# A capacity search in fewer operations, slot ranks computed inside the attention, and filler matmuls in the attention's prologue

## The edit

- The search works on numbers and not on bit patterns: the weight's 30 bits are cut in two halves of 15 that float32 holds exactly. A step is one comparison on a table laid out by expert, a sum, the doubling of the trial value and one update; 30 steps are made in place of 32. The conversion costs five operations before the first step and two in the middle.
- The ranks and slots are no longer computed at the end of the projection. They are computed in units 0 to 2 of the attention: five tallies on TensorE, their copies on ScalarE, two scans on VectorE, all the rest on GpSimd.
- The 64 sends follow one a step from step 32 of the 192 steps on; none is left in the prologue or in the last row.
- VectorE zeroes the idle rows of one stack only (4 fills for 8), ScalarE those of two (8 for 4), and the first unit waits for its own alone.
- TensorE runs 24 filler matmuls at the start of the attention block and one after each row tile of the prologue.
- Semaphore increments that nothing waited for are gone.

```diff
-        TRIALSTEPS = 5
-        TRIALS = 2 * B * MC
-        assert TRIALS >= BITS
+        FILLS = 4 + E
+        HALF_BITS = BITS // 2
+        assert BITS == 2 * HALF_BITS and BITS <= 2 * B * MC
...
-                        pe.wait_ge(trial_done, PRIME + n * MC + m + 1)
-                        nc.tensor.matmul(counted[:, :], ones[:, :], count[:, :], start=True, stop=True).then_inc(count_done, 1)
+                        if n * MC + m < BITS:
+                            pe.wait_ge(trial_done, PRIME + n * MC + m + 1)
+                            nc.tensor.matmul(counted[:, :], ones[:, :], count[:, :], start=True, stop=True).then_inc(count_done, 1)
...
+                link(nc.vector.tensor_tensor(g.gate[:, :, :], by_expert(gate), by_expert(pick), ALU.add))
+
+                def flat(t):
+                    return t[:, :, :].rearrange("p a b -> p (a b)")
+
+                def as_experts(t):
+                    return flat(t).rearrange("p (e t) -> p e t", e=E)
+
+                word, high, low = pick, left, prob
+                link(nc.vector.tensor_scalar(flat(word).bitcast(I32), flat(g.gate).bitcast(I32), HALF_BITS, None, ALU.arith_shift_right))
+                link(nc.vector.tensor_copy(flat(high), flat(word).bitcast(I32)))
+                link(nc.vector.tensor_scalar(flat(word).bitcast(I32), flat(g.gate).bitcast(I32), (1 << HALF_BITS) - 1, None, ALU.bitwise_and))
+                link(nc.vector.tensor_copy(flat(low), flat(word).bitcast(I32)))
+                link(nc.vector.tensor_scalar(flat(low), flat(low), float(1 << HALF_BITS - 1), None, ALU.add))
...
+                def count_trial(r):
+
+                    values = as_experts(high) if r < HALF_BITS else g.gate[:, :, :]
+                    if r % HALF_BITS == 0:
+                        mark(nc.vector.memset(trial[:, :], 0.5))
+                    mark(nc.vector.scalar_tensor_tensor(out=over[:, :, :], in0=values, scalar=2.0 ** (r % HALF_BITS - HALF_BITS),
+                                                        in1=over_tiles(trial), op0=ALU.mult, op1=ALU.is_ge))
                     with nc.allow_low_precision("counts of at most NT are exact in bfloat16"):
                         nc.vector.tensor_reduce(count[:, :], over[:, :, :], AX.X, ALU.add).then_inc(trial_done, 1)
+                    mark(nc.vector.tensor_scalar(grown[:, :], trial[:, :], 2.0, -0.5, ALU.mult, ALU.add))
+
+                def settle(r):
+
+                    dve.wait_ge(count_done, PRIME + r + 1)
+                    mark(nc.vector.scalar_tensor_tensor(out=trial[:, :], in0=counted[:, :], scalar=float(CAP), in1=grown[:, :],
+                                                        op0=ALU.is_ge, op1=ALU.add))
+                    if r == HALF_BITS - 1:
+                        mark(nc.vector.tensor_tensor(as_experts(high), as_experts(high), over_tiles(trial), ALU.subtract))
+                        mark(nc.vector.scalar_tensor_tensor(out=flat(g.gate), in0=flat(high), scalar=float(1 << HALF_BITS),
+                                                            in1=flat(low), op0=ALU.mult, op1=ALU.add))
+                    if r == BITS - 1:
+                        nc.vector.tensor_scalar(g.limit[:, :], trial[:, :], 0.5, None, ALU.subtract)
+                    else:
+                        count_trial(r + 1)
...
-                        dve.wait_ge(count_done, PRIME + n * MC + m + 1)
-                        nc.vector.scalar_tensor_tensor(out=grow[:, :], in0=counted[:, :], scalar=float(CAP), in1=bit[:, :],
-                                                       op0=ALU.is_ge, op1=ALU.mult).then_inc(trial_step, 1)
-                        nc.vector.tensor_scalar(bit[:, :], bit[:, :], 1, None, ALU.logical_shift_right).then_inc(trial_step, 1)
-                        dve.wait_ge(trial_step, PRIME + done + 1)
-                        nc.vector.tensor_tensor(limit[:, :], limit[:, :], grow[:, :], ALU.bitwise_or).then_inc(trial_step, 1)
-                        if more or m < MC - 1:
-                            count_trial(done + 3)
+                        if n * MC + m < BITS:
+                            settle(n * MC + m)
...
-                ranks(0)
...
-                link(nc.vector.tensor_tensor(slot[:, :, :], slot[:, :, :], base[:, :, :].broadcast_to([P, E, NT]), ALU.add))
-                link(nc.vector.tensor_tensor(slot[:, :, :], slot[:, :, :], kept[:, :, :], ALU.mult))
-                for k in range(TOPK):
-                    link(nc.vector.tensor_tensor(pick[:, :, :], hot[k][:, :, :], slot[:, :, :].rearrange("p e t -> p t e"), ALU.mult))
-                    link(nc.vector.tensor_reduce(row[:, :], pick[:, :, :], AX.X, ALU.add))
-                    link(nc.vector.tensor_scalar(g.slots[:, k, :], row[:, :], float(E * CAP), None, ALU.add))
...
+COUNT_ABOVE, RANK_TIES, TOTAL_TIES, RANK_KEPT, TOTAL_KEPT = range(5)
+TALLY_AT = {(0, 4 * 2 + 1): COUNT_ABOVE, (0, 4 * 5 + 1): RANK_TIES, (0, 4 * 8 + 1): TOTAL_TIES, (1, 4 * 5 + 1): RANK_KEPT,
+            (1, 4 * 8 + 1): TOTAL_KEPT}
+RANK_STEPS = {3: "need", NS + 1: "kept", 2 * NS: "slots", 2 * NS + 3: 0, 2 * NS + 6: 1}
+SCANS = {(0, 10): TOTAL_TIES, (1, 10): TOTAL_KEPT}
+SEND_AT = 2 * NS + 8
...
+FILLED_FIRST = 24
...
+                def compare(out, op):
+
+                    for e in range(E):
+                        ins = nc.gpsimd.tensor_scalar(out[:, e, :], g.gate[:, e, :], g.limit[:, e:e + 1], None, op)
+                    return ins
...
+                def ranks(t):
+
+                    pool.wait_ge(tally_in, PRIME + t + 1)
+                    pool.wait_ge(scan_done, PRIME + (1 if t == TOTAL_TIES else 2))
+                    link(nc.gpsimd.tensor_tensor(start[:, :, :], start[:, :, :], totals[:, :, :], ALU.subtract))
+                    link(nc.gpsimd.tensor_tensor(start[:, :, :], start[:, :, :], ranked[:, :, :], ALU.add))
+
+                def rank_step(what):
+                    if what == "need":
+                        pool.wait_ge(tally_in, PRIME + COUNT_ABOVE + 1)
+                        half = PIECE // 2
+                        while half:
+                            link(nc.gpsimd.tensor_tensor(counts[:, :, 0:half], counts[:, :, 0:half], counts[:, :, half:2 * half], ALU.add))
+                            half //= 2
+                        link(nc.gpsimd.tensor_scalar(need[:, :], counts[:, :, 0], -1.0, float(CAP), ALU.mult, ALU.add))
+                    elif what == "kept":
+                        ranks(TOTAL_TIES)
+                        for e in range(E):
+                            ins = nc.gpsimd.tensor_scalar(start[:, e, :], start[:, e, :], need[:, e:e + 1], None, ALU.is_lt)
+                        link(ins)
+                        link(nc.gpsimd.tensor_tensor(start[:, :, :], start[:, :, :], ties[:, :, :], ALU.mult))
+                        nc.gpsimd.tensor_tensor(kept[:, :, :], over[:, :, :], start[:, :, :], ALU.add).then_inc(marks_done, 1)
+                    elif what == "slots":
+                        ranks(TOTAL_KEPT)
+                        link(nc.gpsimd.tensor_tensor(start[:, :, :], start[:, :, :], over_tiles(base), ALU.add))
+                        link(nc.gpsimd.tensor_tensor(start[:, :, :], start[:, :, :], kept[:, :, :], ALU.mult))
+                    else:
+                        link(nc.gpsimd.tensor_tensor(pick[:, :, :], g.hot[what][:, :, :], start[:, :, :].rearrange("p e t -> p t e"), ALU.mult))
+                        half = E // 2
+                        while half:
+                            link(nc.gpsimd.tensor_tensor(pick[:, :, 0:half], pick[:, :, 0:half], pick[:, :, half:2 * half], ALU.add))
+                            half //= 2
+                        link(nc.gpsimd.tensor_scalar(g.slots[:, what, :], pick[:, :, 0], float(E * CAP), None, ALU.add))
...
-                    if last:
-
-                        late, span = NT * TOPK - EARLY, (QUADS - 1) * NS
-                        for n in range(late * (k - TAIL) // span, min(late, late * (k - TAIL + 1) // span)):
-                            send(EARLY + n)
...
+                    if u * NS + s in RANK_STEPS:
+                        rank_step(RANK_STEPS[u * NS + s])
+                    if 0 <= u * NS + s - SEND_AT < NT * TOPK:
+                        send(u * NS + s - SEND_AT)
...
-                for n in range(EARLY):
-                    send(n)
...
+                compare(over, ALU.is_gt).then_inc(marks_done, 1)
+                compare(ties, ALU.is_equal).then_inc(marks_done, 1)
...
-                        if u < STACKS:
+                        if u == 0:
                             pe.wait_ge(idle_set, PRIME + IDLE_PARTS)
+                        elif u < STACKS:
+                            pe.wait_ge(late_set, PRIME + u * IDLE_PARTS)
...
+                def count(t):
+                    free_place(pe, TURN_OF["tally", t, 0])
+                    out = tally_place(t)
+                    pe.wait_ge(marks_done, PRIME + (1, 2, 2, 3, 3)[t])
+                    if t == COUNT_ABOVE:
```

(152 more changed lines are left out.)

74 lines of the change are left out of this document (19 added, 55 removed).

## The program it belongs to

```python
xn = _layernorm(x)                                   # x: 4 x 1024 x 256, so N = 4096 tokens
s = attention(xn)                                    # 16 heads of 16, causal softmax, float32
probs = softmax(xn @ router_w.T)                     # E = 8 experts
topw, topi = jax.lax.top_k(probs, 2)
topw = topw / (topw.sum(-1, keepdims=True) + 1e-06)
fe = topi.reshape(-1); fw = topw.reshape(-1)
order = jnp.lexsort((-fw, fe))                       # by expert, then by falling weight
se = fe[order]
rank = jnp.arange(N * 2) - starts[se]
keep = rank < capacity                               # capacity = 640
disp = zeros((E, capacity + 1, D)).at[se, pos].set(xn[token])
out = experts(disp)                                  # three matrices an expert
x = x + s * silu(out)
```

## Baseline

| what | value |
|---|---|
| median of three runs | 1354.27 us |
| the profiled execution's own time | 1366.7 us |
| span of that profile | 1365.0 us |
| mean granted TensorE clock over the span | 0.947 |
| TensorE busy (matmul) | 1216.3 us, 89% |
| VectorE busy | 1002.8 us, 73% |
| ScalarE busy | 694.4 us, 51% |
| GpSimd busy | 312.1 us, 23% |

### Profiler output for the unedited kernel

How to read it: one execution, slowest core, us unless ns; L and a number is a source line. 1 busy time by engine, 2 the same in 40 slices (tenths; PEclk the granted TensorE clock), 3 DMA queues, 4 the chain that set the end, 5 groups by cost and what they waited for, 6 DMA issues and landing times. The chain is left out here.

```text
span 1365.0 us, 22870 instructions
## 1 busy us (share of the span) xinstructions
PE 1216.3 (89%) x8035; PEld 901.9 (66%) x8035; DVE 1002.8 (73%) x2502; ACT 694.4 (51%) x1434; POOL 312.1 (23%) x351
## 2 busy tenths in 40 slices
PE   6788549999999999989799999999988789999997
PEld 6666424333333333334298999999988768888886
DVE  7789889999999999883055565555663578888873
ACT  3333223777877877867354454454534433333332
POOL 0022060122112112676000000000040544443110
PEclk9999856999999999989599999999989899999999
DMA  8056490435533753441236234532440612222100
GB/s 304 11 201 227 188 223 5 91 57 87 98 73 65 148 105 57 88 89 56 70 114 207 80 119 166 178 121 79 161 139 26 195 33 71 69 69 68 33 17 31
DMA packets 83571, 143.98 MB, mean 105 GB/s; under 512 B 12788, under 2 KB 48502, under 8 KB 83456
## 3 DMA queue, kind: packets, MB, share of 16 engines
q1 hardware_dynamic: 76640, 127.98, 33.6%
q0 software_dynamic: 6144, 13.65, 3.8%
q10 hardware_dynamic: 672, 0.89, 0.5%
HBM read 92.68 MB, written 52.30 MB: 106 GB/s over the span
## 5 line engine op out<-in xcount | busy, mean ns | idle before, releaser
L999 ACT ACTIVATE probs<-scoreT 128x512 f32<-128x512 f32 (+3 forms) x768 | 327.9, 496 | 108.0 <-PE scoreT L951 98.6
L910 PE MATMUL score<-kst,qst 62*128 62x512 f32 (+2 forms) x768 | 261.6, 431 | 27.1 <-DVE kst L1077 24.5
L951 PEld LDWEIGHTS scoreT<-qst,kst 64*128 64x128 f32 x768 | 129.7, 191 | 216.4 <-ACT probs L999 201.9
L951 PE MATMUL scoreT<-qst,kst 64*128 64x512 f32 (+2 forms) x768 | 249.8, 419 | 19.5 <-ACT probs L999 18.1
L1036 DVE CUSTOM_DVE_ANT_0 score<-score,queue 128x128 f32<-128x128 f32 (+3 forms) x512 | 241.4, 508 | 22.6 <-PE score L910 21.8
L1040 DVE TENSOR_REDUCE rowmax<-score 128x1 f32<-128x512 f32 x256 | 172.7, 685 | 12.3 <-PE score L910 10.8
L930 PE MATMUL outps<-probs,vst 128*17 128x512 f32 (+3 forms) x1536 | 169.1, 513 | 5.3 <-POOL probs L873 2.1
L910 PEld LDWEIGHTS score<-kst,qst 62*128 62x128 f32 x768 | 132.5, 196 | 40.4 <-issue 25.1
L873 POOL TENSOR_SCALAR_AFFINE_SELECT probs<-probs 128x512 f32<-128x512 f32 x128 | 81.7, 638 | 326.1 <-ACT probs L999 325.8
L1437 DVE TENSOR_TENSOR hlo<-hidden,hhi 128x320 fp32r<-128x320 f32 x128 | 80.2, 626 | 76.4 <-ACT hhi L1378 76.4
L1378 ACT CAST hhi<-hidden 128x320 fp32r<-128x320 f32 x128 | 58.9, 460 | 133.4 <-DVE hidden L1433 133.4
(11 more groups left out here) (281 smaller groups left out, 3154.6 us busy)
## 6 DMA issues: line engine op xcount, KB each, us to landing
qk_parts<-parts SPq DMA_DIRECT2D x32, 512.0 KB, 2.8
qst<-qk_parts SPq DMA_DIRECT2D x96, 128.0 KB
kst<-qk_parts SPq DMA_DIRECT2D x90, 128.0 KB
fresh<-in_L_ffn_wg SPq DMA_DIRECT2D x8, 1024.0 KB, 6.7
fresh<-in_L_ffn_wu SPq DMA_DIRECT2D x8, 1024.0 KB, 8.7
raw<-in_L_ffn_wd SPq DMA_DIRECT2D x8, 1024.0 KB, 11.5
queues<-zeros SPq DMA_DIRECT2D x10, 512.0 KB, 7.0
queue<-queues SPq DMA_DIRECT2D x8, 640.0 KB, 4.6
```

The lines of the kernel that those rows point to most:

```text
L910: nc.tensor.matmul(bank[:, 0:wide], qst[u % STACKS][part, pair, qt * P:(qt + 1) * P], kst[u % STACKS][part, pair, k0:k0 + wide], start=Tru ...
L951: nc.tensor.matmul(place(u, m)[:, low:BANK], kst[u % STACKS][part, pair, j * P:(j + 1) * P], qst[u % STACKS][part, pair, qc * BANK + low:( ...
L999: nc.scalar.activation(probs[s % 3][:, h, off:BANK], place(u, m)[:, off:BANK], ACT.Exp).then_inc(exp_done, 1)
```

## Measured

New time over old: 1.0295, so slower.

| | before | changed |
|---|---|---|
| median | 1354.26 us (4 runs) | 1394.92 us (4 runs) |
| range | 1353.51 to 1358.24 us | 1391.24 to 1398.99 us |
| profiled execution | 1366.7 us | 1391.24 us |
| its span, mean granted clock | 1365.0 us, 0.947 | 1389.3 us, 0.923 |

The ratio is 1.0295, interval 1.0259 to 1.0330: the change makes the kernel slower by about 41 us.

What follows compares the result with a forecast made beforehand. Three serial stretches ahead of the attention's steady steps were taken to bound the time where the change acts; the terms 11 + 8 + 6 + 4 + 4 - 4 = 29 us gave about 1325 us, range 1310 to 1342 us.

Steps and rivals of the forecast that it cites:

- the term of +4 us for the fillers: Prologue of the attention: fillers bring TensorE's full clock earlier, so the first steady steps gain 4 us.
- The search: Search before the attention: two tiny updates a step vanish; 14 us gained less 3 for the conversions, 11 us.
- The end of the projection: Between search and end of its block: about 12 us of VectorE rank work leave; last stores must drain, 8 us gained.
- The start of the attention: Prologue: four of eight fills before the first row tile leave, then the first stack's loads decide; 6 us gained.
- The last row without sends: Last row of the attention: GpSimd, busy 18 of 20 us, holds masks up; without the sends 4 us come back.
- The ranks inside the attention: Steady steps of the attention: tallies, scans, copies and GpSimd's rank work now stand inside them, 4 us lost.
- The way to the other side: Units 1 to 7: GpSimd's ranks and sends cost 0.5 us a step, some 40 us, giving 1366 us; chance of slower 0.03.

## Afterwards

### Why the prediction was wrong

The forecast was 1325 us; the kernel took 1394.92 us.

**The main cause.** The filler matmuls beside the row tiles, which the forecast took for free, cost about 51 us. Without them the changed kernel took 1344.37 us in place of 1394.92, and its last row maxima came 51.0 us earlier. Put alone into the kernel before, the same fillers brought it from 1356.42 to 1415.41 us. The mechanism has two parts. At the low clock a filler holds TensorE for 0.73 us. And it stands between row tiles that had run beside one another: four of them had taken 1.12 us, while each one next to a filler holds TensorE by itself for 0.50 to 0.72 us. Before, VectorE set the pace, at 0.53 us a row tile; with the filler TensorE set it, at 1.38 us: 66.4 us for 48 tiles in place of 25.6, and another 16 us went in the next 16.

**The step that failed** was the term of +4 us for the fillers, worked out as "VectorE, fully busy, sets its pace; the fillers should bring the full clock earlier, so that the first steady steps gain 4 us". VectorE did set the pace in the kernel before, as the forecast read: 29 of 48 weight loads waited for it. What was drawn from that failed twice:

- The fillers were given no price. Their own time and the lost overlap came to about 51 us, where a gain of 4 us stood in the sum. TensorE could spare some 0.25 us in each tile of 0.53 us (an estimate, 0.53 less a quarter of 1.12), and a pair with a filler needed 1.38 us. Even at the full clock a pair took 0.73 to 0.85 us, more than a row tile without a filler at the low clock.
- The clock did not rise. It stayed at 1.2 GHz (granted clock 0.50) for 99 us, from 162.5 to 261.5 us. TensorE was busy from 164.2 us on with a single gap of 0.7 us, and the steady steps had run for 9 us when the clock rose. The kernel before already pointed that way: in its prologue TensorE was shown busy for 6.96 of 7 us, and its clock was 0.50. A burst long enough to reach the first row tile did start the prologue at 2.4 GHz; the clock fell after 4 us of row tiles and fillers in turn, and the time stayed at 1393.19 us. The Trainium skill, "TensorE: Matmul & The Clock Gate", section "What's actually happening", has the clock released by activity of the engine. For the dense burst of fillers this trace agrees (the clock went to 1.00 some 6 us after its start); for the row tiles with fillers in turn it disagrees, and the measurement decides. Why that work does not bring the full clock was not tested.

One filler costs more between row tiles than in a burst: 56 of them in a row took 15.6 us, 0.28 us each (the first 6 us at the low clock, the rest at the full one), against 0.73 us between row tiles at the low clock and 0.42 us at the full one. The weight loads are a likely reason: a row tile of 512 columns that takes 0.72 us shows a weight load of 0.28 us, and what is left is 0.44 us. The Trainium skill, same page, section "The mechanism", says that a weight load overlaps a running multiply only when it goes to other rows of the array or to the background buffer. The trace agrees for the row tiles: the program puts heads of even and odd number into different halves of the rows, and without fillers between them four row tiles ran in 1.12 us. A filler takes all 128 rows, so it lies across both halves. That this is what keeps its neighbours' weight loads from being hidden was not isolated by a run.

A bf16 filler in one instruction, 0.22 us from start to start, took the kernel to 1.0022 of the kernel before on its chip, against 1.0295 with the float32 filler and 0.9903 without any between the row tiles. A pair took 0.89 us. The loss shrinks with the filler's own time but does not vanish where that would have fitted, since the row tiles still hold TensorE one at a time.

**The other steps**, from the two traces, held in kind; the sizes differ. The marks are the copies of the row maxima, one a unit, counted from 0:

- The search: 11 us were forecast. The products beside it, 91.0 us from first to last, took 77.1 us, less 1.4 us for a later start: 12.5 us. TensorE's side became its limit, as forecast.
- The end of the projection: 8 us forecast for the ranks that leave; from the last product to the first operation of the attention 14.3 us became 5.9, a gain of 8.4 us.
- The start of the attention: 6 us forecast, 3.5 measured. The first row tile waited last for the DMA of its stack, 6.1 us, and no longer for the zeroing.
- The last row without sends: 4 us forecast, 6.9 measured.
- The ranks inside the attention: 4 us lost were forecast, 6.5 measured from copy 1 to copy 3. Without fillers, where the stretch from copy 0 to 1 can be compared too, it was 11.2 us from copy 0 to copy 3 (94.4 us for 83.2), so this term was too small. The part that cost was one chain of GpSimd operations, 5.8 us long, ahead of two masks: TensorE waited 2.5 us for them, and its clock fell after it. With that chain three steps later, no filler present in either kernel, the unit took 28.2 us for 33.9, and the ratio to before went from 0.990 to 0.982. From copy 0 to copy 3 the loss was then 4.0 us.

**The way to the other side** that the forecast named, GpSimd's sends and rank work holding up every step of units 1 to 7, did not happen: from unit 3 on a unit takes 26.87 us with the sends as without them. The kernel came out slower for a reason that the forecast had among its gains.

**What stays open.** Up to the last row maxima the changed kernel is 32.4 us behind, while the medians differ by 40.7 us. The two profiled executions cannot tell where the other 8 us are, since that of before was 12 us longer than its median. The kernel without fillers likewise won 18.6 us up to that mark and 12 us in its median.

### What to carry to other kernels

Filler work is free only within the time that its engine really has to spare. The busy time does not tell how much that is: here TensorE was shown busy for 6.96 of 7 us and, by the estimate from its first four, could have run nearly twice as many row tiles in that time, since two could be in flight together. Read from start to start how long a piece of work holds the engine when it waits for nobody, and compare that with the pace; then ask what the filler will stand between. Work that ran side by side may run one after the other with something in its middle, and a filler small enough for the gap still costs. When a wake-up of the clock is the aim, look first whether that stretch, kept dense, holds the full clock at all; one run with a long burst ahead of it answers that. Long chains moved to an idle engine belong behind its last short, urgent operation, not in front of it.

### What the runs showed of the hardware

- TensorE's clock stayed at 1.2 GHz for 97 us of work with one gap of 0.7 us, for the most part pairs of a float32r product of 62 rows and a float32 product of 128 rows and columns, and it fell from 2.4 to 1.2 GHz after 4 us of the same pairs. 24 of the fillers in a row had raised it.
- Float32r products of 62 rows in different halves of the array's rows run beside one another: at the low clock four of them, with 1664 columns in sum, took 1.12 us. In turn with a product on all 128 rows one of 512 columns took 0.72 us and one of 256 columns 0.51, from start to start; that is 0.21 us for 256 columns and 0.29 us on top of each.
- A VectorE operation can be held up by GpSimd's: the search's comparison takes 0.42 us alone and 1.36 to 1.55 us in each of the seven places where it starts beside a GpSimd subtraction. In order of time:

```profile
109.55 0.42 DVE L541 SCALAR_TENSOR_TENSOR reached<-gate_by_expert,trial 128x256 bf16<-128x256 f32 x1
```

```profile
111.34 2.74 POOL L276 TENSOR_TENSOR split<-turned_all,split 128x512 fp32r<-128x512 f32 x2 [7.95 <-ACT split L387]
111.38 1.54 DVE L541 SCALAR_TENSOR_TENSOR reached<-gate_by_expert,trial 128x256 bf16<-128x256 f32 x1
```

- The comparison of the search fell from 0.65 to 0.42 us. Its table lies by expert now, and the instruction is another one, which also scales the table; no run tells the two apart.
- One GpSimd comparison of 128x32 takes 0.34 us (eight in 2.69 us), half the time of an operation on 128x256 (0.67 us): eight small ones cost four large ones.
